# Head 0's stack by transfers, four direct tiles, late projections in fp32, and the last context in two token halves, in an eight-core vision tower

### What is the reference?

```python
def _L1_attn_ref(x, Q, K, VO):          # x: layer-normed tokens, D = 64, 8 heads, rank R = 32
    q = jnp.einsum('btd,hrd->bhtr', x, Q)
    k = jnp.einsum('bud,hrd->bhur', x, K)
    scores = jnp.einsum('bhtr,bhur->bhtu', q, k) / sqrt(d)
    attn = jax.nn.softmax(scores, axis=-1)
    ctx = jnp.einsum('bhtu,bud->bhtd', attn, x)
    return jnp.einsum('bhtd,hde->bte', ctx, VO)
...
h = h + _L1_attn_ref(_layernorm(h, axis=-1), L1_attn_Q, L1_attn_K, L1_attn_VO)
h = h + _L1_ffn_ref(_layernorm(h, axis=-1), ...)   # router, top 2 of 8 experts, gelu
```

### Which lines change?

Head 0 has four direct tiles and its stack goes by transfers as the others do (its place is second in the order; GpSimd's queue issues the keys of heads 1, 2, 4 and 5). The copies of ScalarE and GpSimd for that stack go, and so do the fp32r splits of tokens and weights for the late projections, which are now plain fp32 matmuls of `xhat` with the table's weights. All step tables are set anew: three filler matmuls in place of six, the values turned at step 4 in place of -3. The last pair's context is computed in two token halves, in two banks; its copy, head output, reciprocal, sum and statistics go by halves too, and there are fewer fillers behind it. Left out of the diff are the declarations that fall away.

```diff
@@ -39,25 +39,25 @@
 DUOS = HEADS // 2
 SLOTS = 3
 BOTH = 2 * (D + 1)
-DIRECT = 2
-POOL_KEYS = (2, 4, 5)
-STACK_ORDER = (1, 2, 3, 4, 5, 6, 7)
+DIRECT = 4
+POOL_KEYS = (1, 2, 4, 5)
+STACK_ORDER = (1, 0, 2, 3, 4, 5, 6, 7)
 FIRST_STEP = -4
-TILE_STEPS = (-4, -4, -4, -4, -3, -3, -2, -2, 2, 5, 6, 10, 11, 11, 12, 12,
-              15, 16, 18, 21, 24, 24, 26, 27, 30, 30, 32, 33, 36, 39, 39, 42)
-TURN_STEPS = (-2, 4, 12, 16, 26, 31, 38, 47)
-PROJECTION_STEPS = (-4, -4, -4)
-VALUE_STEP = -3
-CONTEXT_STEPS = ((10, 11, 11, 14, 14, 17, 21),
-                 (25, 27, 27, 31, 31, 37, 37),
-                 (41, 41, 50, 50, 50, 50, 50),
+TILE_STEPS = (-4, -4, -4, -4, -3, -2, 0, 1, 4, 5, 5, 9, 10, 11, 12, 13,
+              15, 15, 19, 20, 24, 24, 27, 27, 31, 31, 36, 36, 39, 39, 41, 42)
+TURN_STEPS = (-2, 5, 12, 19, 25, 31, 39, 46)
+PROJECTION_STEPS = (-4, -3, -1)
+VALUE_STEP = 4
+CONTEXT_STEPS = ((9, 9, 11, 13, 13, 18, 22),
+                 (25, 25, 30, 30, 34, 34, 34),
+                 (38, 38, 38, 40, 40, 47, 47),
                  (56, 56, 56, 56, 56, 56, 56))
-COPY_STEPS = (21, 38, 50, 56)
-OUT_STEPS = (45, 47, 53, 56)
+COPY_STEPS = (22, 34, 47, 56)
+OUT_STEPS = (45, 49, 52, 56)
 LOWEST = -44.0
 WARM_START, WARM_WEIGHTS, WARM_CONSTANTS, WARM_ROWS, WARM_STACKS, WARM_LOGITS = 14, 3, 2, 4, 1, 3
-WARM_PARTS, WARM_SUM = 6, 6
-FILL_STEPS = (-3, -1, 1, 3, 3, 3)
+WARM_PARTS, WARM_SUM = 6, 3
+FILL_STEPS = (-4, -2, 1)
 HG = 4
 E0, E1 = 4, 8
 PAIRS = E1 // 2
...
@@ -256,6 +254,7 @@
         WEIGHT_BANKS, TOKEN_BANK, VO_BANK = (5, 6), 7, 5
 
         MAX_SLOTS, SCORE_BANKS, CTX_BANK = ((0, 1), (2, 3)), (4, 5, 7), 6
+        LAST_BANKS = (CTX_BANK, SCORE_BANKS[0])
         ROUTER_AT = NT * D
         XV_BANK, HT_BANK = 6, 7
         QK_BANKS = (0, 1, 2)
...
@@ -388,46 +387,21 @@
                 nc.gpsimd.tensor_tensor(xs[h][other, :], xhat[mine, :], xs[h][mine, :].bitcast(F32), ALU.subtract).then_inc(stack_lo, 1)
                 pool.wait_ge(stack_lo, h + 1)
 
-            pool.wait_ge(table_in["att"], 16)
-            pool.wait_ge(gates_ready, 1)
-            for n, (k, name, dst, source) in enumerate(((0, "qw", slice(0, D), slice(0, D)), (0, "qw", slice(D, 128), slice(0, D)),
-                                                        (1, "kw", slice(0, 128), slice(0, 128)))):
-                weights = A(name)[source, 128:256]
-                nc.gpsimd.tensor_copy(late_hi[dst, k, :], weights).then_inc(late_weights, 1)
-                pool.wait_ge(late_weights, 2 * n + 1)
-                nc.gpsimd.tensor_tensor(late_lo[dst, k, :], weights, late_hi[source, k, :].bitcast(F32), ALU.subtract).then_inc(late_weights, 1)
-                pool.wait_ge(late_weights, 2 * n + 2)
-
             pool.wait_ge(normed, 2 * ATT + 2)
             nc.gpsimd.tensor_copy(straddle[0:D, 0:TK // 2], xhat[0:D, HALF - TK // 2:HALF]).then_inc(straddle_in, 1)
             pool.wait_ge(straddle_in, 1)
             nc.gpsimd.tensor_copy(straddle[D:128, TK // 2:TK], xhat[D:128, 0:TK // 2]).then_inc(straddle_in, 1)
             pool.wait_ge(straddle_in, 2)
 
-            def late_stack(h):
-
-                mine, other = slice(h * D, (h + 1) * D), slice((1 - h) * D, (2 - h) * D)
-                nc.gpsimd.tensor_copy(xs[h][mine, :], xhat[mine, :]).then_inc(late_rows, 1)
-                pool.wait_ge(late_rows, 2 * h + 1)
-                nc.gpsimd.tensor_tensor(xs[h][other, :], xhat[mine, :], xs[h][mine, :].bitcast(F32), ALU.subtract).then_inc(late_rows, 1)
-                pool.wait_ge(late_rows, 2 * h + 2)
-
-            late_stack(0)
-            for n, (dst, source, row) in enumerate(((Ks, KL, R), (Qs, QL, 2 * R))):
-                pool.wait_ge(qk_lo[0], 3)
-                nc.gpsimd.tensor_copy(dst[row:row + R, 0, :], source[0:R, 0, :].bitcast(F32)).then_inc(stacked_lo, 1)
-                pool.wait_ge(stacked_lo, n + 1)
-
-            for n in POOL_KEYS[:1]:
+            for n in POOL_KEYS[:2]:
                 key_stack(pool, n)
-            late_stack(1)
             for n in range(3):
 
                 hi, lo = parts(n, 1)
                 pool.wait_ge(ring_done, RELEASED_AT["project", n] + 1)
                 nc.gpsimd.tensor_tensor(lo, whole[:, n, :], hi.bitcast(F32), ALU.subtract).then_inc(qk_lo[1], 1)
                 pool.wait_ge(qk_lo[1], n + 1)
-            for n in POOL_KEYS[1:]:
+            for n in POOL_KEYS[2:]:
                 key_stack(pool, n)
 
             for m in range(DUOS - 1):
...
@@ -558,16 +532,6 @@
             high_part(2)
             set_apart(1)
 
-            def stack_head(k):
-
-                scalar.wait_ge(qk_hi, 3)
-                dst, source = ((Qs, QH), (Ks, KH))[k]
-                for row in ((0, R), (0, 2 * R))[k]:
-                    nc.scalar.activation(dst[row:row + R, 0, :], source[0:R, 0, :].bitcast(F32), ACT.Copy).then_inc(stacked_hi, 1)
-
-            stack_head(0)
-            stack_head(1)
-
             def projected(n):
                 scalar.wait_ge(ring_full, RING_AT["project", n] + 1)
                 nc.scalar.activation(parts(n, 1)[0], bank(ring_bank("project", n)), ACT.Copy).then_inc(qk_hi, 1)
...
@@ -584,6 +548,13 @@
                 if m >= 2:
                     scalar.wait_ge(max_full, SLOT_AT["out", m - 2] + 1)
                 nc.scalar.activation(CT[:, m % 2, :], bank(CTX_BANK), ACT.Copy).then_inc(ctx_done, 1)
+
+            def last_context_out():
+                m = DUOS - 1
+                scalar.wait_ge(max_full, SLOT_AT["out", m - 2] + 1)
+                for part in range(2):
+                    scalar.wait_ge(av_done, m + part + 1)
+                    nc.scalar.activation(CT[:, m % 2, part_of(part)], bank(LAST_BANKS[part], QUARTER), ACT.Copy).then_inc(ctx_done, 1)
 
             def values_in():
 
...
@@ -600,7 +571,10 @@
                 if s == VALUE_STEP:
                     values_in()
                 for m in at_step(COPY_STEPS, s):
-                    context_out(m)
+                    if m < DUOS - 1:
+                        context_out(m)
+                    else:
+                        last_context_out()
 
 
             def features_in(h):
...
@@ -856,15 +830,16 @@
 
             norm(ATT, token_rows, 0)
 
-            def projection(dst, n, columns):
+            def projection(dst, n, g, columns=slice(0, HALF)):
 
                 rows = slice(0, D) if n == 0 else slice((n - 1) * D, n * D)
-                return mm(dst[:, columns], A("qw" if n == 0 else "kw")[rows, 0:128], xhat[rows, columns])
+                weights = A("qw" if n == 0 else "kw").rearrange("p (g n) -> p g n", g=2)
+                return mm(dst[:, columns], weights[rows, g, :], xhat[rows, columns])
 
             for part in range(2):
                 pe.wait_ge(normed, 2 * ATT + part + 1)
                 for n in range(3):
-                    last = projection(bank(QK_BANKS[n]), n, part_of(part))
+                    last = projection(bank(QK_BANKS[n]), n, 0, part_of(part))
                     if part == 1:
                         last.then_inc(qk_full, 1)
             busy(WARM_PARTS, CTX_BANK)
...
@@ -888,18 +863,14 @@
                     pe.wait_ge(max_done, at - 2 + 1)
 
             def stack_in(n):
-                if n == 0:
-                    pe.wait_ge(stacked_hi, 4)
-                    pe.wait_ge(stacked_lo, 2)
-                else:
-                    pe.wait_ge(queries_in[n], 16 * 3)
-                    pe.wait_ge(keys_in[n], 16 * 3)
+                pe.wait_ge(queries_in[n], 16 * 3)
+                pe.wait_ge(keys_in[n], 16 * 3)
 
             def max_tile(k):
 
                 n, t = divmod(k, NT)
                 slot_free("tile", k)
-                if k == DIRECT or n > 0 and t == 0:
+                if n > 0 and t == 0:
                     stack_in(n)
                 for c in range(2):
                     dst = P[0:T, slot("tile", k)[c], 0:HALF]
...
@@ -925,11 +896,7 @@
 
             def project(n):
                 ring_free("project", n)
-                half = max(n - 1, 0)
-                pe.wait_ge(late_weights, 6)
-                pe.wait_ge(late_rows, 2 * half + 2)
-                mm(bank(ring_bank("project", n)), late_hi[:, min(n, 1), :], xs[half][:, :], True, False)
-                mm(bank(ring_bank("project", n)), late_lo[:, min(n, 1), :], xs[half][:, :], False, True).then_inc(ring_full, 1)
+                projection(bank(ring_bank("project", n)), n, 1).then_inc(ring_full, 1)
 
             def score(s):
 
...
@@ -954,6 +921,30 @@
                               skip_group_check=True)
                 if j == KT - 1:
                     last.then_inc(av_done, 1)
+
+            def last_context():
+
+                m = DUOS - 1
+                pe.wait_ge(ctx_done, m)
+                for part in range(2):
+                    for j in range(KT):
+                        if part == 0:
+                            pe.wait_ge(ring_done, RELEASED_AT["score", KT * (2 * m + 1) + j] + 1)
+                        for h in range(2):
```

(65 more changed lines are left out.)

### What does the profiler show before the change?

The page is one execution under the profiler, slowest core; times in us unless marked ns, Lnnn a source line. Parts: engine busy times, 40 slices in busy tenths (PEclk is TensorE's granted clock), DMA queues, the critical chain, the costliest instruction groups (busy, mean ns, idle before and its releaser), DMA issues.

```text
span 124.3 us, 1891 instructions; the slowest of 8 cores (122.0 to 124.3 us)
## 1 busy us (share of the span) xinstructions
PE 114.6 (92%) x632; PEld 65.5 (53%) x632; DVE 75.7 (61%) x202; ACT 67.3 (54%) x150; POOL 34.2 (28%) x54
## 2 busy tenths in 40 slices
PE   6889999979999999769999999999999999999980
PEld 2356744537654375547655545655458454357440
DVE  0094576653863445786899889888876402066570
ACT  4003777977898065952575356745667543108800
POOL 7950004551460006698810000000000804002000
PEclk9999999999999999995999999999999999999999
DMA  2999950000000000374675410000000000000002
GB/s 47 243 236 327 270 143 3 0 0 3 0 0 5 0 0 0 98 196 120 157 194 130 99 32 0 0 0 0 0 5 3 0 0 0 0 5 0 0 0 97
DMA packets 3657, 7.50 MB, mean 60 GB/s; under 512 B 876, under 2 KB 2060, under 8 KB 3648
## 3 DMA queue, kind: packets, MB, share of 16 engines
q1 hardware_dynamic: 3216, 6.33, 19.6%
q0 software_dynamic: 288, 0.90, 2.9%
q10 hardware_dynamic: 144, 0.15, 0.4%
HBM read 3.92 MB, written 0.30 MB: 34 GB/s over the span
## 4 chain that ended last, share of the span: by engine, by line
PE 65%; ACT 10%; DVE 10%; DMA 4%; POOL 4%; issue 3%; DVEq 0%; POOLq 0%; ACTq 0%
PE P L629 62%; DMA XT<-xt 4%; ACT rs L456 2%; ACT rs L458 2%; POOL Ks L313 1%; ACT L507 1%; DVE xhat L1159 1%; DVE bst L1080 1%; DVE OUT L1347 1%; DVE KL L1284 1%; POOL xs L388 1%; POOL xs L412 1%; PE P L975 1%; ACT sq L466 1%; PE P L1010 1%
## 5 line engine op out<-in xcount | busy, mean ns | idle before, releaser
L1291 DVE TENSOR_REDUCE nmx<-P 98x1 f32<-98x784 f32 x32 | 30.0, 970 | 5.6 <-PE P L629 5.3
L579 ACT ACTIVATE PT<-P 112x392 f32<-112x392 f32 x42 | 19.0, 498 | 11.1 <-PE P L629 10.4
L629 PE MATMUL P<-zeros 128*128 128x512 bf16 x66 | 20.2, 414 | 1.0 <-DVE zeros L1071 1.0
L629 PE MATMUL P<-PT,XV 112*64 112x392 f32 x84 | 21.0, 503 | 0.0
L629 PE MATMUL P<-Qs,Ks 104*112 104x392 f32 x56 | 18.1, 385 | 0.3 <-ACT PT L579 0.2
L629 PE MATMUL P<-Ks,Qs 96*98 96x392 f32 x60 | 15.8, 367 | 0.7 <-ACT Ks L566 0.7
L441 POOL TENSOR_TENSOR OUT<-OUT,part 98x256 f32<-98x256 f32 x6 | 4.4, 726 | 38.5 <-DVE part L1326 38.1
L629 PEld LDWEIGHTS P<-Qs,Ks 104*112 104x112 f32 x56 | 9.2, 175 | 9.5 <-issue 4.5
L629 PEld LDWEIGHTS P<-zeros 128*128 128x128 bf16 x66 | 6.3, 107 | 9.4 <-issue 4.3
L629 PEld LDWEIGHTS P<-Ks,Qs 96*98 96x98 f32 x60 | 9.7, 173 | 2.6 <-DVE nmx L1291 1.4
L629 PE MATMUL P<-first_layers,XV 112*64 112x392 f32 x28 | 10.5, 503 | 0.0
(11 more groups left out here) (236 smaller groups left out, 197.6 us busy)
## 6 DMA issues: line engine op xcount, KB each, us to landing
Ks<-KH SPq DMA_DIRECT2D x8, 98.0 KB, 2.2
Qs<-QH SPq DMA_DIRECT2D x14, 49.0 KB, 2.6
weights_moe<-table_moe SPq DMA_DIRECT2D x1, 640.5 KB, 10.9
XT<-xt SPq DMA_DIRECT2D x2, 294.0 KB
XF<-xf SPq DMA_DIRECT2D x2, 294.0 KB, 7.6
Ks<-KH POOLq DMA_DIRECT2D x6, 98.0 KB, 2.8
weights_att<-table_att SPq DMA_DIRECT2D x1, 544.5 KB, 11.8
weights_mid<-table_mid SPq DMA_DIRECT2D x1, 516.5 KB, 9.0
```

Source lines behind the costliest of these rows:

```text
L579: nc.scalar.activation(PT[n % SLOTS][:, u, :], P[0:TK, ring_bank("score", s), 0:HALF], ACT.Exp, scale=float(D) ** -0.5)\
L629: return nc.tensor.matmul(dst, lhsT, rhs, start=start, stop=stop, **more)
L1291: nc.vector.tensor_reduce(nmx[:, k // NT % 2, k % NT:k % NT + 1], P[0:T, b0:b0 + 2, 0:HALF], AX.XY, ALU.max, negate=True)\
```

### How long did it take before?

| | |
|---|---|
| time, median of 3 runs | 126.46 us (126.1 to 126.46) |
| the profiled execution | 126.14 us, span of its slowest core 124.3 us |
| spans of the eight cores | 122.0 to 124.3 us |
| busy share of the span | PE 92%, PEld 53%, DVE 61%, ACT 54%, POOL 28% |
| chain that ended last | PE 65%, ACT 10%, DVE 10%, DMA 4%, POOL 4%, issue 3% |
| granted TensorE clock, mean | 0.984 on core 1 (the slowest), 0.999 on core 3, 1.000 on five others |
| exponential, 112x392 | 498 ns each, 56 of them |
| max reduction, 98x784 | 970 ns each, 32 of them |
| context copy, 128x392 | 496 ns each, 4 of them |

### Faster or slower?

The kernel now needs 1.2% less time.

The changed kernel takes 124.97 us (median of 4, 124.67 to 125.21) against 126.38 us for the kernel before, timed beside it. The ratio is 0.988, with a 95% interval from 0.9856 to 0.9905: 1.4 us less. The profiled execution took 125.21 us, and its slowest core, core 3, has a span of 123.4 us. The spans of the eight cores run from 120.5 to 123.4 us.

What follows compares the result with a forecast made beforehand. Where the change acts, TensorE's order of work was taken to set the end. Gains of 1.2 us at the start and 0.9 us at the end take 126.46 to about 124.3 us, range 123.1 to 126.0 us.

Steps and rivals of the forecast that it cites:

- Step 1: Between head-0 projections and first score: TensorE's idle waits, 0.71 us for ScalarE's copies and 1.06 us for GpSimd's split, both go.
- Step 2: Before the attention steps: head 0's stack is in at about 57 us, first score at 57 to 57.5, 2 to 2.5 earlier.
- Step 3: Behind the first score: two tiles and turned values cost 2.2 us of TensorE, less 0.7 us of fillers, partly in waiting steps.
- the net gain of the start: Earlier first score less the work given back behind it: 1.2 us net, from 0.4 to 2.
- Step 4: Behind the last context: in halves, part of the copy and VectorE's first half overlap TensorE, 0.8 to 1 us less.
- The fear of a lost clock: Head 0's stack lands 3 us late, idle TensorE loses its clock in the dense part: 127.2 us; chance of slower 0.09.

### Why was the prediction right, and where its steps missed?

**The outcome and its main cause.** The kernel became 1.4 us faster, 124.97 us against 126.38 us (0.988, from 0.9856 to 0.9905); 124.3 us was forecast, with a range of 123.1 to 126.0 us. The main cause is that TensorE reaches the first score 1.0 us earlier, because its two waits ahead of it (0.71 us for ScalarE's copies, 1.06 us for GpSimd's fp32r split of the tokens) are gone, and that almost none of this is given back behind it. With the start part alone (four direct tiles, the stack by transfers, plain fp32 late projections, the new step tables) and the old end, the last context started 0.93 us earlier behind the attention projections, and the kernel took 125.59 us against 126.22 us (ratio 0.9918, from 0.9883 to 0.9954). One piece of it has nearly this effect by itself: with only the late projections made plain fp32 in the old kernel, so that GpSimd's split and its wait go, the last context started 0.77 us earlier and the kernel took 125.32 us against 126.22 us (0.993, from 0.9893 to 0.9966). The times don't tell these two kernels apart. In the full change that piece is spent again, as its three projections stand apart and take 2.55 us, where the old ones took 2.40 us with the wait. There the gain hangs on the two tiles and the turned values that now stand behind the first score: with them put back ahead of it, the last context came 2.2 us later. The four direct tiles and the transfers were not tested one by one.

**Step 1, both waits ahead of the first score go.** Right. Before, TensorE waited 0.71 us for ScalarE's copies and 1.06 us for GpSimd; after, it is busy for 4.00 of 4 us in both windows from 52 to 60 us.

**Step 2, the first score 2 to 2.5 us earlier, at 57 to 57.5 us, set by the arrival of head 0's stack.** This step missed. It came 1.0 us earlier, at 58.60 us, with TensorE busy without a pause. Two terms were too small. The one that set the score is the fp32 projection: I scaled the attention projections to 0.55 to 0.65 us for 392 columns. Three of them one after the other do take 1.51 us (0.50 us each). Spread out between other matmuls, as the change has them, each takes 0.85 us until the next work starts, so three cost 2.55 us. A likely reason, from the layout and not tested by itself, is that the second and third use different rows (0 to 63 and 64 to 127) and overlap when they stand next to each other; in the row of three, records of two matmuls start 0.01 us apart twice, and of one that stands alone they start 0.43 us apart. The other term is the landing of the stack: nine issues and 2.5 us to land gave about 57 us, but the last one started at 54.16 us and landed 3.86 us later, at 58.02 us. That is 0.58 us before the score, so it didn't set it; but no size of the projections could have brought the score to 57 or 57.5 us.

**Step 3, about 1 us given back, since two tiles and the turned values (2.2 us) now stand behind the first score.** Missed the other way. From the first score to the last context it is 42.65 us against 42.58 us before, so less than 0.1 us was given back. Counted from each matmul's start to the next, the moved work takes 1.7 us there and not 2.2. About 0.5 us of it takes the place of three filler matmuls. Another 1.1 us is taken up at the 56 scores, which hold TensorE for 13.18 us in place of 14.28. I read that as waits for ScalarE's exponentials (0.5 us each); the trace names ScalarE behind the one idle stretch that it shows among the early scores, 0.17 us before and 0.10 us after. With the same tiles and values put back ahead of the first score, it is 42.07 us from there to the last context, but the first score came 2.8 us later (0.79 us of it a new wait for VectorE's maxima), and the kernel took 126.95 us, slower than the 126.22 us of before. Steps 2 and 3 were off by about 1 us each in opposite directions, so the net gain of the start, forecast as 1.2 us, came out at 0.93 us; that it came so near was luck.

**Step 4, the halves at the end save 0.8 to 1 us.** The mechanism was right and its size somewhat too large: from the last context to the top-8 search it is 9.81 us against 10.49 us, 0.68 us less. VectorE now runs two reciprocals of 0.17 us and two sums of 0.86 us, where one of 0.21 us and one of 1.62 us stood, so a part of the overlap is spent.

**What the prediction had not seen: the clock behind the halves.** The fear of a lost clock was placed at the start; it came at the end. The halves and the fewer fillers (four in place of eight) leave one pause of 0.56 us, in which TensorE waits for the second half of VectorE's sum, and TensorE is busy for about 3.45 of the 4 us from 106 to 110 us (3.75 to 3.85 us before). Then the granted clock falls below 1.00 on some cores, down to 0.57 between 110 and 114 us, and these need 8.8 us in place of 7.5 us for the last mixture of experts. That was so on 2 and 4 of 8 cores in two profiles of the changed kernel, on 5 of 8 with the end part alone, on 2 of 8 with the work put ahead of the first score, and on none of 24 in three kernels with the old end. All 32 cores of the four profiles with the new end have the pause and 13 lost the clock, so the pause makes the loss possible and doesn't decide it. The end part alone made the kernel slower (126.66 us against 126.22 us; 1.0036, from 1.0002 to 1.0071) though its chain was shorter. With three more filler matmuls, two of them in the pause, and the halves as they are, it happened on no core of the profile, and the kernel took 124.86 us against 125.40 us on the same chip. So the unfilled pause costs the clock and not the halves themselves. The levels are 1.2 and 2.4 GHz; a window that shows 0.57 spent most of its time at the lower one. The Trainium skill, "TensorE: Matmul & The Clock Gate", in its part on the HAM clock gate, says that "the default state is throttled, and activity releases the throttle". The trace agrees as to the direction: with 3.45 us of busy time in 4 the clock was lost on 6 of 16 cores of the changed kernel, and with 3.97 us on none of 8.

**The sum.** Forecast 1.2 + 0.9 = 2.1 us, measured 1.4 us. By the trace of core 3 the two parts are 0.93 + 0.68 = 1.6 us; the lost clock takes part of that back on the cores that it meets. The old kernel has a lost clock too, in another place: in its profile the slowest core ran at 0.63 of the clock between 56 and 60 us, right behind the 1.07 us wait for GpSimd, and reached the first score 1.2 us later than the others. In 32 timed executions of the old kernel 21 of 256 cores have a mean clock of 0.986 or less, and in the ten of the start part alone and of the plain late projections alone none of 80 has. So a part of the measured gain may be this, by an estimate from the medians about 0.1 us: the executions of the old kernel without such a core, timed with these two, have a median of 126.08 us, and all together 126.22 us. What the end part adds to the start part in the full change can't be told from the times: 0.9918 (0.9883 to 0.9954) without it, 0.988 and 0.9906 with it.

### What carries over to other kernels?

Before work is split on another engine to save TensorE passes, compare the wait with the passes: here three plain fp32 projections in a row beat six fp32r matmuls with a wait of 1.06 us among them (1.55 us against 2.40 us from the first to the next max tile), while the same three spread out cost 2.55 us. Work that stands ahead of a chain's start can be nearly free a few steps behind it, where another engine sets the pace (here 0.6 us in place of 2.8 us); try its place before its size. And when a stage is shortened by halving it, look at the granted clock of the stage behind it on all cores: the one pause left unfilled between the halves cost more here (1.3 us on a core) than the halves saved (0.68 us), and filler matmuls sized to the pause cost nothing (9.80 us from the last context to the search with and without them).

### What did the runs show of the hardware?

- The lost clock has one price in the last stage: 7.51 to 7.53 us or 8.80 to 8.83 us from the top-8 search to the last sum, on each of 64 cores in eight profiles, and nothing between. Which cores pay differs from run to run.
- The fall comes late: on the 13 cores that pay, PEclk is still 1.00 through the pause and falls only behind it, at 109.93 us at the earliest. On core 3 of the changed kernel the pause ends at 108.95 us and the clock falls at 111.74 us.
- A plain fp32 matmul of 392 columns with 64 rows takes 0.85 us until the next matmul when it stands alone, on each of eight cores, and 0.50 us in a row of three.
- From the end of the last sum to the end of the span, which is mostly the closing transfer, it is 2.9 to 4.0 us over the cores before and 3.2 to 4.5 us after. This scatter is as large as either part of the change, so spans of single cores say little, and the starts and ends of stages in the trace say more.
